# The first half's state-space chain, up to the recurrence, moved into the attention's last batches

### What does this kernel compute?

```python
x = x + _L0_xattn_ref(_layernorm(x), ctx_1024, ctx_1024, w_q, w_kv, w_concat)   # 16 heads of 32, one shared k and v
x = x + _L0_attn_ref(_layernorm(x), W_in, dw_weight, dw_bias, W_bc, W_out, skip, A_log, dt_bias)
...
proj = jnp.einsum('btd,od->bto', x, W_in)
gate, value_raw, params = ...                      # 1024, 1024, 32 heads x 2
conv = dw_bias + sum((xp[:, k:k + Tlen, :] * dw_weight[:, k] for k in range(4)))
value = jax.nn.silu(conv)
dt = jnp.clip(jax.nn.softplus(params[..., 0] + dt_bias), 1e-4, 0.1)
kd = 0.5 * jax.nn.sigmoid(params[..., 1])
bc = jnp.einsum('bti,oi->bto', value, W_bc)        # then normalised: Bz, Bx, Cz, Cx, 32 states per head
def step(carry, inp):                              # 64 steps in time
    S = 1.0 / (1.0 + dt_t[..., None] * k_t[..., None] + (dt_t * dt_t)[..., None] * A)
    z = S[..., None] * (z - dtE * A[None, :, :, None] * s + dtE * (Bz_t[..., None] * u_t[:, :, None, :]))
    s = s + dtE * z + dtE * (Bx_t[..., None] * u_t[:, :, None, :])
    y = jnp.einsum('bhn,bhnd->bhd', Cz_t, z) + jnp.einsum('bhn,bhnd->bhd', Cx_t, s)
```

### What was edited?

Batches 10 to 15 of the attention get pieces of what came behind it:

- concat products, each with its residual and its statistics: tiles 0 to 3 one at a time in batches 10 to 12, in the side bank; tiles 4 to 6 in batch 15, in banks 5 to 7; tile 7 between the first `bc` products;
- the first half's normalisation, a tile at a time, in batches 11 to 13, in the side bank; its scale by Ln and Exp on ScalarE in place of Sqrt and a reciprocal;
- the first half's parameters in batch 14, now for each half apart and cut in twelve parts; the second half's parameters come in the groups 0 and 1 of the first half;
- value products 0 to 3 in batch 14 (side bank), 4 to 7 in batch 15 (banks 4 to 7), all eight silus in one row at tile 8 of batch 15;
- 22 of the 64 steps of the recurrence in batch 15, two for each key tile; 42 after it;
- the second half's normalisation between the `bc` products of group 0.

The row maxima keep their ring of banks 4 to 7. The buffers are laid out anew so that all this can live beside the attention's, and the weights' chunks 2 to 5 use the two weight buffers in another order.

```diff
-KV_AT, Q_AT, V_AT, TURN_AT = (0, 5), 9, 12, 10
+Q_AT, V_AT, TURN_AT = 9, 12, 10
-CONST_AT = (11, 10)
+CONST_AT = (5, 10)
+CAT_AT = ((10, 4), (10, 10), (11, 4), (12, 4))
+CATBANK = (SIDE, SIDE, SIDE, SIDE, 5, 6, 7, 4)
+LN_AT = ((11, 10), (12, 10), (13, 4), (13, 10))
+VAL_AT = ((14, 2), (14, 5), (14, 8), (14, 11), (15, 2), (15, 3), (15, 4), (15, 5))
+VALBANK = (SIDE, SIDE, SIDE, SIDE, 4, 5, 6, 7)
+PARAM_AT, DT_AT, DAMP_AT = (14, 0), (14, 10), (14, 8)
+PART_AT = {3: (0, 1), 4: (2, 3), 5: (4, 5), 6: (6, 7), 7: (8,), 10: (9,), 11: (10, 11)}
+SPREAD_AT = {(14, 12): (0, 1), (15, 0): (2, 3), (15, 11): (4, 5), (15, 12): (6, 7)}
+SPREADBANK = (5, 4, 6, 7)
+SILU_AT, SCALE_AT = (15, 8), (15, 12)
+STEPS_AT = (0, 0, 2, 2, 2, 2, 2, 2, 2, 2, 2, 2, 2)
+LOW_AT, X1_AT = {10: (0, 1, 2), 11: (3, 4, 5), 12: (6, 7)}, {9: (4, 5), 10: (6,)}
+REST = 20
...
+        def kv_at(b):
+
+            return (0, 5) if b < 10 else (0, 6)
...
+        def side_free(eng, use):
+
+            if use_no[use] == 0:
+                return
+            prev = uses[use_no[use] - 1]
+            if prev[0] == "cat":
+                eng.wait_ge(s_x1, prev[1] + 1)
+            elif prev[0] == "ln":
+                eng.wait_ge(ln_sems[2][5], prev[1] + 1)
+            elif prev[0] == "val":
+                eng.wait_ge(s_cv, prev[1] + 1)
+            elif prev[0] == "param":
+                eng.wait_ge(s_pe1, 2)
+            else:
+                eng.wait_ge(s_side, side_count(use))
...
+                    if (b, kt) in CAT_AT:
+                        cat(CAT_AT.index((b, kt)))
+                    if (b, kt) in LN_AT:
+                        ln_turn(LN_AT.index((b, kt)))
+                    if (b, kt) == PARAM_AT:
+                        params(0)
+                    if (b, kt) == DT_AT:
+                        dt_turn(0)
+                    if (b, kt) in VAL_AT:
+                        value_early(VAL_AT.index((b, kt)))
+                    for use in SPREAD_AT.get((b, kt), ()):
+                        spread(use // 4, use % 4)
+                    if (b, kt) == SILU_AT:
+                        for t in (4, 5, 6):
+                            cat(t)
...
+                    if hf == 0 and g == 0:
+                        bc(0, 0)
+                        cat(7)
+                        bc(0, 1)
+                        pe.wait_ge(s_bcc, 8)
+                        layer_norm(3, range(2))
+                        bc(0, 2)
+                        layer_norm(3, range(2, 4))
+                        bc(0, 3)
+                        values(0)
+                        ss(0)
+                        params(1)
+                        continue
...
+            def residual_1(t):
+
+                dve.wait_ge(s_y, t + 1)
+                V.scalar_tensor_tensor(x[:, t, :], ps[:, CATBANK[t], :], UNS, x[:, t, :], ALU.mult, ALU.add).then_inc(s_x1, 1)
+                dve.wait_ge(s_x1, t + 1)
+                link(V.bn_stats(stats[:, t, :], x[:, t, :]))
+                link(V.bn_aggr(mv[:, t, :], stats[:, t, :]))
+                V.tensor_scalar(rstd[:, t:t + 1], mv[:, t:t + 1, 1], EPS, None, ALU.add).then_inc(s_v1, 1)
...
-            normalise(2, xbh, xbl)
-            moments(3, lambda i: dve.wait_ge(s_x1, i + 1))
-            normalise(3, early_h, early_l)
-            params()
+            ln_late = halves_of(3, early_h, early_l)
+            ln_late[0](0)
+            ln_late[0](1)
+            advance(REST)
+            residual_1(7)
+            for i in range(2):
+                ln_late[1](i)
+                ln_late[0](i + 2)
+            advance(2 * TH - done[0])
+            for i in range(2, 4):
+                ln_late[1](i)
...
                 for g in range(NG):
                     vectors(g)
+                    if hf == 0 and g == 0:
+                        for part in range(9):
+                            params(1, part)
+                    if hf == 0 and g == 1:
+                        for part in range(9, 12):
+                            params(1, part)
+                        dve.wait_ge(s_grow, 2)
+                    if hf == 0 and g == 2:
+                        dve.wait_ge(s_dtc, 2)
                     chunk(g)
```

More of the change, by code:

```diff
@@ L156, in build @@
         cursor[0] = 0
+        vh = carve(VC * HT // 2, F16).rearrange("p (v t) -> p v t", v=VC)
+        vl = carve(VC * HT // 2, F16).rearrange("p (v t) -> p v t", v=VC)
+        plane = (T + 1) * 2 * NS
+        psi0_at = cursor[0]
+        psi_all = [carve(2 * plane)]
+        coef0 = psi_all[0][:, (TH + 1) * 2 * NS:(TH + 1) * 2 * NS + 2 * TH * NS].rearrange("p (j t s) -> p j t s", j=2, t=TH)
+        assert (TH + 1) * 2 * NS + 2 * TH * NS <= plane
+        rm = carve(4 * NS).rearrange("p (j x) -> p j x", j=2)
+        assert cursor[0] <= 2 * DC * NKEY
+        cursor[0] = 2 * DC * NKEY
+        xb_at = cursor[0]
         xbh = carve(DC * HT // 2, F16).rearrange("p (c t) -> p c t", c=DC)
         xbl = carve(DC * HT // 2, F16).rearrange("p (c t) -> p c t", c=DC)
+        val_at = cursor[0]
         val = carve(VC * HT).rearrange("p (v t) -> p v t", v=VC)
[L160 to L166, removed]
+        assert cursor[0] <= 2 * DC * NKEY + 12 * H * T // 2
+        psi1_at = cursor[0]
+        psi_all.append(carve(2 * plane))
         psi = [a.rearrange("p (j t x) -> p j t x", j=2, t=T + 1) for a in psi_all]
@@ L185, in build, with param_rows @@
         d = carve(2 * HT).rearrange("p (j t) -> p j t", j=2)
+        assert cursor[0] <= wp_at
+        cursor[0] = wp_at
+        dtt = carve(256).rearrange("p (b h) -> p b h", b=4)
+        ut = [carve(512).rearrange("p (b i) -> p b i", b=4) for _ in range(2)]
+        assert cursor[0] <= late_at
+        cursor[0] = late_at
+        t2 = carve(2 * HT).rearrange("p (j t) -> p j t", j=2)
+        pd = carve(2 * HT, F16).rearrange("p (f j t) -> p f j t", f=2, j=2)
+        coef = carve(2 * TH * NS).rearrange("p (j t s) -> p j t s", j=2, t=TH)
+        growth = carve(2 * HT).rearrange("p (f t) -> p f t", f=2)
+        rc = carve(HT)
         xn_b = t2
         gtmp = bt
-        prod = kk[0:64, 0:HT + HB]
-        prod_inv = d[0:64, 0, :]
-        cursor[0] = 0
+        def param_rows(a):
+            rows = arena[:, a + HT + HB:a + 5 * HT + HB].rearrange("p (j t) -> p j t", j=4)
+            return rows, arena[:, a:a + HT + HB]
+        cp, prod = zip(param_rows(0), param_rows(psi1_at + 2 * plane - 5 * HT - HB))
+        cursor[0] = xb_at
         xn_c = carve(2 * D).rearrange("p (u d) -> p u d", u=2)
@@ L586, in pv, with cat @@
                 last.then_inc(s_pv, 1)
+            def cat(t):
+                if t == 0:
+                    weights_there(pe, 1)
+                if t < 4:
+                    side_free(pe, ("cat", t))
+                elif t < 7:
+                    pe.wait_ge(s_cv, t + 2)
+                pe.wait_ge(s_oh, 2 * t + 2)
+                pe.wait_ge(s_ol, 2 * t + 2)
+                w_hi, w_lo = (w[:, 1, :].rearrange("p (c n) -> p c n", c=DC) for w in (wh, wl))
+                k = 0
+                for a, b in ((oth, w_hi), (oth, w_lo), (otl, w_hi)):
+                    for c in range(DC):
+                        last = mm(bank(CATBANK[t]), a[:, c, t * P:(t + 1) * P], b[:, c, :], start=(k == 0), stop=(k == 3 * DC - 1))
+                        k += 1
+                last.then_inc(s_y, 1)
@@ new lines, in ln_turn, with wide @@
+            def ln_turn(i):
+                pe.wait_ge(ln_sems[2][2], i + 1)
+                side_free(pe, ("ln", i))
+                for c in range(DC):
+                    last = nc.tensor.transpose(bank(SIDE)[:, c * P:(c + 1) * P], xn_b[:, i % 2, c * P:(c + 1) * P], ident[:, :])
+                last.then_inc(ln_sems[2][3], 1)
+            def wide(half, n, v, dst, done):
+                s = chunk_at(half, n + v // 4)
+                if v % 4 == 0:
+                    weights_there(pe, s)
+                hi = wh[:, slot(s), :].rearrange("p (c n) -> p c n", c=DC)
+                lo = wl[:, slot(s), :].rearrange("p (c n) -> p c n", c=DC)
+                cols = slice((v % 4) * P, (v % 4 + 1) * P)
+                k = 0
+                for a, b in ((hi, xbh), (hi, xbl), (lo, xbh)):
+                    for c in range(DC):
+                        last = mm(dst, a[:, c, cols], b[:, c, :], start=(k == 0), stop=(k == 3 * DC - 1))
+                        k += 1
+                last.then_inc(done, 1)
@@ new lines, in value_early, with params @@
+            def value_early(v):
+                if v == 0:
+                    pe.wait_ge(ln_sems[2][4], 4)
+                    pe.wait_ge(ln_sems[2][5], 4)
+                if v < 4:
+                    side_free(pe, ("val", v))
+                if v == 4:
+                    pe.wait_ge(s_bcc, 4)
+                wide(0, 0, v, bank(VALBANK[v]), s_vp)
+            def params(hf):
+                pe.wait_ge(ln_sems[2 + hf][4], 4)
+                pe.wait_ge(ln_sems[2 + hf][5], 4)
+                pe.wait_ge(s_cact, 2)
```

(203 more changed lines are left out.)

325 lines of the change are left out of this document (151 added, 174 removed).

### Where does the old version spend its time?

How to read it: one execution, slowest core, us unless ns; L and a number is a source line. 1 busy time by engine, 2 the same in 40 slices (tenths; PEclk the granted TensorE clock), 3 DMA queues, 4 the chain that set the end, 5 groups by cost and what they waited for, 6 DMA issues and landing times.

```text
span 1518.7 us, 27105 instructions
## 1 busy us (share of the span) xinstructions
PE 1319.6 (87%) x11458; PEld 618.6 (41%) x11458; DVE 1015.0 (67%) x1666; ACT 619.5 (41%) x1080; POOL 222.8 (15%) x166
## 2 busy tenths in 40 slices
PE   4799999999999998936759999975989999997778
PEld 3243344344444443312325554543434554553343
DVE  7766677777776776368668887776636778454642
ACT  5255555556555555364313323323334333322220
POOL 5575455454300000000000000000000000000000
PEclk8799999999999999967869998996999999998889
DMA  6868656555423200000213334330213433332101
GB/s 266 306 248 314 232 198 223 205 215 205 171 88 114 90 1 2 28 1 28 83 49 104 113 99 121 95 118 28 76 64 119 122 102 111 114 115 66 66 9 47
DMA packets 52056, 180.52 MB, mean 119 GB/s; under 512 B 6432, under 2 KB 6816, under 8 KB 49888
## 3 DMA queue, kind: packets, MB, share of 16 engines
q1 hardware_dynamic: 50928, 178.58, 34.0%
q10 hardware_dynamic: 1008, 0.23, 0.1%
HBM read 147.32 MB, written 31.46 MB: 118 GB/s over the span
## 4 chain that ended last, share of the span: by engine, by line
PE 68%; DVE 22%; ACT 4%; DMA 4%; issue 3%; SPq 0%; DVEq 0%; ACTq 0%
PE ps L743 17%; PE ps L583 12%; PE ps L523 6%; PE ps L570 6%; PE ps L554 6%; PE ps L782 3%; PE ps L666 3%; PE ps L872 3%; DMA arena<-norm_rows 2%; DVE arena L1495 2%; DVE arena L1498 2%; DVE arena L1303 1%; PE ps L936 1%; DVE arena L1333 1%; PE ps L649 1%
## 5 line engine op out<-in xcount | busy, mean ns | idle before, releaser
L1333 DVE TENSOR_REDUCE arena<-ps 128x1 f32<-128x802 f32 x256 | 248.4, 989 | 143.6 <-PE ps L554 142.2
L1041 ACT ACTIVATE arena<-ps 128x512 f32<-128x512 f32 (+1 forms) x416 | 228.5, 596 | 162.4 <-PE ps L570 160.5
L743 PE MATMUL ps<-arena,wh 128*128 128x512 f16 x1024 | 257.6, 410 | 10.5 <-ACT arena L1127 10.5
L743 PEld LDWEIGHTS ps<-arena,wh 128*128 128x128 f16 x1024 | 104.8, 104 | 146.6 <-issue 35.3
L570 PE MATMUL ps<-arena 104*128 104x512 f16 (+1 forms) x416 | 156.7, 388 | 0.3 <-ACT arena L1041 0.3
L554 PE MATMUL ps<-arena 96*128 96x401 f16 x512 | 133.2, 344 | 5.4 <-issue 2.9
L583 PE MATMUL ps<-arena 128*32 128x256 f32 (+1 forms) x1664 | 133.9, 393 | 3.9 <-DVE arena L1352 3.9
L583 PE MATMUL ps<-arena,ones 128*32 128x256 f32 (+1 forms) x1664 | 129.4, 383 | 0.0
L743 PE MATMUL ps<-arena,wl 128*128 128x512 f16 x512 | 120.9, 379 | 0.0
L463 POOL TENSOR_TENSOR wl<-wst,wh 128x1024 f16<-128x1024 f32 x50 | 107.0, 2140 | 4.2
L523 PE MATMUL ps<-arena 128*64 128x400 f32 (+1 forms) x512 | 104.1, 554 | 1.7 <-DVE arena L1315 1.6
(11 more groups left out here) (231 smaller groups left out, 1693.6 us busy)
## 6 DMA issues: line engine op xcount, KB each, us to landing
arena<-in_ctx SPq DMA_DIRECT2D x16, 3202.0 KB, 11.9
wst<-in_w SPq DMA_DIRECT2D x52, 512.0 KB, 7.2
wh<-w SPq DMA_DIRECT2D x46, 512.0 KB, 3.6
wl<-w SPq DMA_DIRECT2D x46, 512.0 KB, 4.5
arena<-norm_rows SPq DMA_DIRECT2D x64, 256.0 KB, 5.0
w<-wh SPq DMA_DIRECT2D x48, 256.0 KB, 4.8
w<-wl SPq DMA_DIRECT2D x48, 256.0 KB, 5.9
norm_rows<-arena SPq DMA_DIRECT2D x16, 256.0 KB, 2.0
```

The costliest lines, as they stand in the source:

```text
L743: last = mm(bank(j), a[:, c, j % 2, :], b[:, c, :], start=(k == 0), stop=(k == 3 * VC - 1))
L1041: f(pr[k % 2][0:nk, 512 * q:512 * q + 512], ps[0:nk, n % 2, :], ACT.Exp, scale=SC).then_inc(s_exp, 1)
L1333: V.tensor_reduce(mxp[:, n // 2, n % 2:n % 2 + 1], ps[:, o:o + 2, 0:KB], AX.XY, ALU.max).then_inc(s_itemfree, 1)
```

### What were the times without the change?

| | before |
|---|---|
| median of 3 runs | 1522.88 us (1519.73 to 1524.65) |
| the profiled execution | 1520.4 us, span 1518.7 us |
| TensorE matmul busy | 1319.6 us, 87% |
| VectorE busy | 1015.0 us, 67% |
| ScalarE busy | 619.5 us, 41% |
| share of the chain that ended last | TensorE 68%, VectorE 22%, ScalarE 4%, DMA 4%, issue 3% |

### Faster or slower?

Change in run time: +0.56%.

The change makes the kernel slower: 1528.37 us (1526.44 to 1533.69, seven runs) against 1519.73 us of the kernel before (seven runs, too). The ratio is 1.0056, with an interval of 1.0035 to 1.0078.

What follows compares the result with a forecast made beforehand. TensorE was taken to set the attention's pace, with VectorE binding in batch 14. The sum was 1523 - 116 + 70 + 13 = 1490 us, 8 in 10 between 1462 and 1517.

Steps and rivals of the forecast that it cites:

- the price in the attention: Attention batches 10 to 15: moved pieces paid at TensorE's price, or VectorE's where that fills up; 70 us in all.
- The gain behind the attention: Stretch from attention's end to first scaling of B and C, TensorE mostly waiting: 174 us shrinks to near 58, gaining about 116.
- the 42 steps: Behind the attention, on VectorE: 42 steps of two 0.29 us operations stay there, about 27 us with their gaps.
- the residual and the normalisation: Behind the attention, on VectorE: one residual and the second normalisation stay there, about 15 us.
- the determinant to the scaling: Behind the attention: determinant, scaling and the trip of the rows through DRAM stay there, about 13 us.
- The second half's parameter chain in the first two groups: First two groups: the chain, now alone, adds up to 18 us to VectorE; 13 counted, as there is some slack.
- Batches 10 to 13: Attention batches 10 to 13: the moved pieces were counted to add 18 us.
- Batch 14: Attention batch 14: 20 us more counted, with an 18 us parameter chain in a batch of about 27 us.
- VectorE binds: Batch 14: VectorE, not TensorE, sets the time, with the 18 us parameter chain beside maxima and convolutions.
- Batch 15: Last attention batch: all three engines reach about 40 us of work where it took 20; 32 us more counted.
- The strongest way to a slower kernel: Attention: TensorE waits for VectorE to empty side banks, maxima's ring runs dry, batches grow 110 us; 1535 us; slower 0.11.

### Why was the prediction wrong?

The prediction was 1490 us: 1523 us before, less a gain of 116 us behind the attention, plus 70 us paid in the attention and 13 us in the first groups. Measured were 1528.37 us. The step that failed is the price in the attention: 112.5 us were paid there, 42.5 us more than counted, and the other two terms came out within 3 us. The main cause lies in waits: in the attention TensorE waited 42 us more, and its unmoved matmuls took 21 us longer at a lower granted clock, 63 us in all, where the sum had 14 us.

- **The gain behind the attention: right.** From the attention's last reciprocal to the first scaling of B and C it is 54.7 us now and was 172.9 us before. That is 118.2 us gained, where 116 were forecast, and its terms came out too: the 42 steps took 27.4 us (about 27), the residual and the normalisation 12 (15), the determinant to the scaling 12 (13). One reading in it was wrong, without a part in the sum: TensorE did not mostly wait in the old stretch, it was busy for 104.30 of 172.90 us, at a mean granted clock of 0.76.
- **The second half's parameter chain in the first two groups: right.** The first two groups take 13.8 us more and all sixteen 11.7; 13 were forecast.
- **The price in the attention: wrong, and this step made the outcome.** 70 us were counted and 112.5 us were paid. 56 us of the 70 were TensorE's work, and that was even too much: the moved pieces come to about 49 us by an estimate at the full clock, namely four concat products of 2.6 us and four turns of transposes (2.5 us) in batches 10 to 13, 14 us of products in batch 14, and 21.7 us more busy time in batch 15, which runs at the full granted clock. What was left out is what the pieces do to an engine that runs in order and had hardly waited. From batch 5 to 15 TensorE's idle time grew by about 42 us and its busy time by about 70 us. Of the 70 us, 49 are the pieces' work; the other 21 us, by subtraction, are the same matmuls at a lower granted clock: the mean went from 0.97 to 0.93 in batches 5 to 9, from 1.00 to 0.96 in batches 10 to 13 and from 0.94 to 0.86 in batch 14. Against the 70 us, batches 5 to 9 cost 18 us more, 10 to 13 cost 20 more, batch 14 12 more, and batch 15 7 less.
- **Batches 5 to 9 were not looked at at all.** The change also moves the preparation of the constants (selection matrices and small weights, on VectorE) from batches 11 to 15 to batches 5 to 9, and the sum has no term for it. There the constants stand ahead of the low half of the queries, for which TensorE's transposes of the values wait. Those batches grew by 17.9 us, with TensorE's work unchanged (1622 matmuls in both): its waits took 9.9 us of this and its busy time grew by 7.9 us, as the mean granted clock went from 0.97 to 0.93. With the constants put later, into batches 9 to 13, the changed kernel took 1516.1 us, 0.25% faster than before. With nothing but the constants moved early, the kernel before took 1544.22 us, 25 us more. This is the main cause of a slower kernel in place of a slightly faster one: it is worth 12 of the 38 us by which the forecast missed.
- **Batches 10 to 13 cost 38 us and not 18.** TensorE waited 18 us there, where it had waited for nothing. A third of it comes from none of the moved pieces: the second key product was put one tile later and its low half ahead of the row maximum in VectorE's order. Those two moves alone, in the kernel before, cost four waits of 1.53 us and 6.6 us of the kernel's time. The rest, by the trace, are waits for the residual and the normalisation's low half to empty the side bank (7.7 us), and for ScalarE, whose exponentials stand behind the normalisation's high half (4.3 us).
- **Batch 14 cost 32 us and not 20.** Three value products waited 10.1 us for VectorE to make the convolution of the one before. "VectorE binds" was the right direction but not the right measure: VectorE is busy for only 37.70 of 59.90 us there. It is its order that binds, the parameter chain's parts standing ahead of the convolutions; with six of their operations (4.1 us) left out the batch took 54.4 us in place of 60.0.
- **Batch 15 cost 25 us and not 32**, the one term that was too dear: it makes no maxima, and TensorE is idle for only 4.8 us there. So 7 us of the shortfall elsewhere are hidden in the total, by luck.

The clock, where rows show it: TensorE's timeline in batch 14 has a value product's first eight matmuls once without a wait before them and once behind a wait of 4.24 us.

```profile
640.68 1.90 PE L697 MATMUL ps<-arena,wh 128*128 128x512 f16 x8
...
653.69 3.25 PE L697 MATMUL ps<-arena,wh 128*128 128x512 f16 x8 [4.24 <-DVE arena L1715]
```

1.90 us become 3.25 us. The mean granted clock, where 1.00 is the higher of its two levels (2.4 GHz, the lower is 1.2), was 1.00 from 640.68 to 643.40 us and 0.58 from 653.69 to 656.00 us; over the whole batch it was 0.86, and 0.94 in the kernel before. The Trainium skill, "TensorE: Matmul & The Clock Gate", Part 1, says that the engine's clock is gated to half after it has been idle and is let up to full by activity; the rows agree, as these eight matmuls take 1.7 times as long behind the wait. A wait of TensorE can thus be paid a second time in the work that follows, though not each one is: batch 11 has 4.7 us of idle time, in shorter waits, and a mean clock of 1.00.

The strongest way to a slower kernel that the prediction named, batches longer by 110 us as TensorE waits for VectorE to empty banks and the maxima's ring runs dry, is what came about in size (112.5 us), but only in part by that way: 17.9 us lie in batches that have none of the pieces, and the ring did not run dry, as TensorE's waits in batches 10 to 14 show none for its banks. The forecast gave a slower kernel 0.11. Where TensorE is busy for all of a batch (129.03 of 129.03 us in batches 10 to 13 before) each wait adds to the time, and the forecast gave each piece its engine time, with only 14 us above TensorE's work for everything that engines in order do to one another.

What stays open: the 42 us of waits are told apart by the trace's releasers, and only three of their sources were put to a run (the constants, the key product's tile, the parameter chain). The waits for the side bank in batches 10 to 13, about 8 us, and those for ScalarE in batches 10 to 14, 5.8 us, were not.

### What carries over to other kernels?

Where one engine is busy all the time and runs in order, price a moved piece by what stands behind it in each engine's order, and not by its duration: here 49 us of moved work and two small moves cost 113 us, the rest in waits and at a lower granted clock. Look first at the small moves that make room for a change; two of them here, constants six batches earlier, and a product one tile later with its low half ahead of the row maximum, cost 25 us and 7 us when each was tried without the rest. A window view batch by batch, which takes in the stretches that a change is not meant to touch, shows where to look.

### What did the hardware show that was not expected?

VectorE's copy of 32x1024 half-precision values takes 0.42 us when no GpSimd operation is under way as it begins. When one is, the copy ends 0.3 us behind that operation's end, whatever is left of it. In the kernel before, with the constants early, the copy that begins at 419.20 us, in a GpSimd operation that ends at 421.25, ends at 421.53. The four copies from 298 to 420 us there, all begun in a GpSimd operation and with constants ahead of them, took 1.15 to 2.33 us, and the one at 461 us, with constants ahead too but with no more work on GpSimd, 0.42 us. In the kernel before, five of the six copies from 257 to 437 us took 0.42 us; the sixth began at 293.72 us, 0.11 us into a GpSimd operation, and took 1.21 us.

It goes the other way too: the copy at 365.79 us there began 0.05 us ahead of a GpSimd operation and took 0.42 us, and it is GpSimd's operation that took 1.27 us, where the same one took 1.04 us at 257.76 us. In these rows whichever began first ran through and the other waited for it. A cast of 32x1024 went from 0.68 to 1.49 us in the same way, while the four operations that read PSUM took 1.73 us in both. The Trainium skill, "GPSIMD Engine Reference", 1. Specifications, says that GpSimd shares its SBUF interfaces with VectorE and contends with instructions of VectorE that run in a two-port mode or have two SBUF inputs; the times of the copies and casts here agree with it, and in which mode they ran no run shows.

So it counts when a VectorE copy begins: 1 to 3 us of constants ahead of it cost up to 1.9 us more, as they pushed its start into a GpSimd operation.
